# Weights of the first stage loaded in paced pieces, and rows loaded earlier in a transformer layer on eight cores

## What was changed

In the first stage the tile of x and its row of cosines and sines become one load of 1 MB and 64 KB, the two small constants are asked for first, and the norm weights come already spread over 128 partitions. The weights of K and V come in four pieces each, with a semaphore for each piece, so that a matmul waits for its own quarter; the 16 pieces of Q follow two per tile, behind the rotary table of tiles 0 to 7.

In the second stage the y tiles get four semaphores. For parts 1 and 2, y tiles 0 and 1 are loaded at the end of the gate and up products of the pass before, into blocks 2 and 3 of the norm tile; tiles 2 and 3 at that pass's last down product, and x behind them. Part 0 loads all four y tiles ahead of x. The norm tile is laid out by row tile (`ln4`), not by column chunk. The x1 rows that the down product is added to are loaded a whole block of columns at once: in passes 0 and 1 into the same four buffers as before, at step s = 2 of the block that needs them; in pass 2 one block ahead into 16 buffers in `hm`, where there were 4. The W tokens beside the norms go from 4, 2 and four times 1 to 6, 3 and four times 2.

```diff
-    o = [("E", "loadx", pt, 0, 0)] + [("E", "loady", pt, k, 0) for k in range(2)] + [("W", 6)]
+    o = [("E", "loady", pt, k, 0) for k in range(0 if pt.n == 0 else 2, 4)]
+    o += [("E", "loadx", pt, 0, 0), ("W", 6 if pt.n == 0 else 2)]
     for k in range(4):
         for h in range(2):
             o += [("P", "ytr", pt, k, h), ("E", "ytr", pt, k, h)]
-        if k < 2:
-            o.append(("E", "loady", pt, k + 2, 0))
...
-    o += [("W", 4), ("E", "sq", pt, 0, 0), ("E", "ln", pt, 0, 0), ("W", 2)]
+    o += [("W", 6), ("E", "sq", pt, 0, 0), ("E", "ln", pt, 0, 0), ("W", 3)]
...
-        o.append(("W", 1))
+        o.append(("W", 2))
...
+    o += [("E", "x1", ps, cb, 0) for cb in range(ps.ne)]
...
+            if s == 2 and cb and cb + ps.ne - 1 < 4:
+                o.append(("E", "x1", ps, cb + ps.ne - 1, 0))
...
+    return o + [("E", "loady", nxt, k, 0) for k in range(2)] + down_order(ps, NF)
...
-                        s.dma_start(xb[0][:], xp[ORD[0] * 128:(ORD[0] + 1) * 128, :]).then_inc(ldx[0], 16)
                         s.dma_start(idb[:], idb_in).then_inc(res, 16)
                         s.dma_start(cvr[:], cvals[None, :].broadcast_to([128, 2])).then_inc(res, 16)
-                        s.dma_start(xb[1][:], xp[ORD[1] * 128:(ORD[1] + 1) * 128, :]).then_inc(ldx[1], 16)
-                        s.dma_start(nwr[:, 0:128], knw[None, :].broadcast_to([128, 128])).then_inc(nwl, 16)
-                        s.dma_start(nwr[:, 256:384], qnw[None, :].broadcast_to([128, 128])).then_inc(nwl, 16)
                         for i, p in enumerate(ORD):
                             if i >= 2:
                                 s.wait_ge(tbk, i - 1)
-                            s.dma_start(csb[i % 2][:], cs[p * 128:(p + 1) * 128, :]).then_inc(ldc[i % 2], 16)
-                            if i >= 2:
                                 s.wait_ge(aap, i - 1)
-                                s.dma_start(xb[i % 2][:], xp[p * 128:(p + 1) * 128, :]).then_inc(ldx[i % 2], 16)
+                            s.dma_start(xb[i % 2][:], xp[p * 128:(p + 1) * 128, :]).then_inc(ldx[i % 2], 16)
+                            if i == 0:
+                                for k in range(2):
+                                    s.dma_start(nwr[:, k * 256:k * 256 + 128],
+                                                nws_in[:, k * 128:(k + 1) * 128]).then_inc(nwl, 16)
...
-                        p.dma_start(wkb[:], wk).then_inc(lwk, 16)
-                        p.dma_start(wvb[:], wv).then_inc(lwv, 16)
-                        for g in range(G):
-                            p.dma_start(wqb[g][:], wq[g]).then_inc(lwq[g], 16)
+                        def piece(dst, src, k, done):
+                            p.dma_start(dst[:, k * 2048:(k + 1) * 2048],
+                                        src[:, k * 2048:(k + 1) * 2048]).then_inc(done, 16)
+
+                        for k in range(4):
+                            piece(wkb, wk, k, lwk[k])
+                        for k in range(4):
+                            piece(wvb, wv, k, lwv[k])
...
-                            p.wait_ge(ldc[i % 2], 16 * (i // 2 + 1))
+                            p.wait_ge(ldx[i % 2], 16 * (i // 2 + 1))
...
+                            if i < 8:
+                                for k in (2 * i, 2 * i + 1):
+                                    piece(wqb[k // 4], wq[k // 4], k % 4, lwq[k // 4])
...
+                                if parts and c % 4 == 0:
+                                    t.wait_ge(parts[c // 4], 16)
...
-                def x1_chunk(i):
-                    cb, k = divmod(i, p.ntl)
-                    q = q0 + i
-                    if q >= 4:
-                        s.wait_ge(ost[q % 4], 16 * (q // 4))
-                    s.dma_start(B.xr[q % 4][:], x1d[(r0 + k) * 128:(r0 + k + 1) * 128, cb * 512:(cb + 1) * 512]) \
-                        .then_inc(lxr[q % 4], 16)
-
                 if kind == "loadx":
-                    if p.n < 3:
-                        for i in range(4):
-                            if r0:
-                                s.wait_ge(ost[i], 4 * q0)
-                            s.dma_start(B.xr[i][:], bo[None, i * 512:(i + 1) * 512].broadcast_to([128, 512])) \
-                                .then_inc(ldbo, 16)
                     if r0:
                         s.wait_ge(fap, r0)
                         s.wait_ge(ftr, 2 * r0)
@@ -663,31 +658,47 @@
                     for k in range(4):
                         s.dma_start(p.x1(k), xp[2 * (r0 + k) * 128:(2 * (r0 + k) + 1) * 128, 0:C]) \
                             .then_inc(ldx1, 16)
+                    if p.n < 3:
+                        for i in range(4):
+                            if r0:
+                                s.wait_ge(ost[i], 4 * q0)
+                            s.dma_start(B.xr[i][:], bo[None, i * 512:(i + 1) * 512].broadcast_to([128, 512])) \
+                                .then_inc(ldbo, 16)
                 elif kind == "loady":
                     r = r0 + a
                     s.wait_ge(yst[0], 16 * (2 * r + 2))
                     s.wait_ge(yst[1], 16 * (2 * r + 2))
-                    if a >= 2:
-                        s.wait_ge(ytr, 2 * (r - 1))
-                    s.dma_start(p.row(a), yd[r]).then_inc(ldy[r % 2], 16)
+                    if p.n == 3:
+                        if a >= 2:
+                            s.wait_ge(ytr, 2 * (r - 1))
+                    elif r0:
+                        if a < 2:
+                            s.wait_ge(um, p.n * NF)
+                        else:
+                            s.wait_ge(dmm, q0)
+                    s.dma_start(p.yrow(a), yd[r]).then_inc(ldy[a], 16)
+                elif kind == "x1":
+                    if p.ne == 2:
+                        s.wait_ge(um, (p.e0 + p.ne) * NF)
+                    elif a == 0:
+                        s.wait_ge(bia, r0 + p.ntl)
+                    if a == 0:
+                        for k in range(4):
+                            s.wait_ge(xst[k], 16 * (p.e0 + p.ne))
+                    for k in range(p.ntl):
+                        r = r0 + k
+                        d, n = p.chunk(a, k)
+                        if n:
+                            s.wait_ge(p.ost(a, k), 16 * n)
+                        s.dma_start(d, x1d[r * 128:(r + 1) * 128, a * 512:(a + 1) * 512]).then_inc(p.lx(a, k), 16)
                 elif kind == "o" and a == 3:
                     r = r0 + b
                     s.wait_ge(oev, q0 + 12 + b + 1)
                     s.dma_start(x1d[r * 128:(r + 1) * 128, :], p.x1(b)).then_inc(xst[b], 16)
-                elif kind == "rad" and a == 0:
-                    s.wait_ge(bia, r0 + p.ntl)
-                    for k in range(4):
-                        s.wait_ge(xst[k], 16 * (p.e0 + p.ne))
-                    for i in range(3):
-                        x1_chunk(i)
                 elif kind == "d":
-                    i = a * p.ntl + b
-                    q = q0 + i
-                    s.wait_ge(dev, q + 1)
-                    s.dma_start(out[(r0 + b) * 128:(r0 + b + 1) * 128, a * 512:(a + 1) * 512], B.xr[q % 4][:]) \
-                        .then_inc(ost[q % 4], 16)
-                    if i + 3 < 4 * p.ntl:
-                        x1_chunk(i + 3)
+                    s.wait_ge(dev, q0 + a * p.ntl + b + 1)
+                    s.dma_start(out[(r0 + b) * 128:(r0 + b + 1) * 128, a * 512:(a + 1) * 512], p.chunk(a, b)[0]) \
+                        .then_inc(p.ost(a, b), 16)
...
+                def ln_block(k):
+                    return ln2f[:, k * 2048:(k + 1) * 2048]
+
+                def ln_blocks(k):
+                    return ln_block(k).rearrange("p (c t) -> p c t", c=CC)
+
+                def y_row(k):
+                    return ln_block(k + 2) if k < 2 else row_of(k)
+
+                ln4 = ln2f[:].rearrange("p (k z) -> p k z", k=4)
+                parts = [Part(n, x1_of, row_of, y_row,
+                              lambda c, k: ln_blocks(k)[:, c, :],
+                              lambda k, h: ln_blocks(k)[:, 8 * h:8 * h + 8, :],
+                              lambda c, k: ln_blocks(k)[:, c, :],
+                              lambda k, h: ln_blocks(k)[:, 8 * h:8 * h + 8, :],
+                              lambda c: ln4[:, :, c * 128:(c + 1) * 128]) for n in range(3)]
...
+                for ps in passes[0:2]:
+                    ps.chunk = lambda cb, k, n=ps.n: (B.xr[k][:], 4 * n + cb)
+                    ps.lx = lambda cb, k: lxr[k]
+                    ps.ost = lambda cb, k: ost[k]
+                passes[2].chunk = lambda cb, k: (hm[:, (cb % 2 * 8 + k) * 1024:(cb % 2 * 8 + k + 1) * 1024]
+                                                 .bitcast(F32), cb // 2)
+                passes[2].lx = lambda cb, k: lxe[cb % 2 * 8 + k]
+                passes[2].ost = lambda cb, k: oxe[cb % 2 * 8 + k]
```

(78 more changed lines are left out.)

3 lines of the change are left out of this document (1 added, 2 removed).

## What the kernel has to compute

```python
# attention: H=16 heads of 128, G=4 key/value groups, causal, with rotary embedding
q = rope(rmsnorm(x @ Wq.T)); k = rope(rmsnorm(x @ Wk.T)); v = x @ Wv.T
att = 50 * tanh((q @ k.T) / sqrt(128) / 50)        # causal
y = softmax(att) @ v
x1 = x_in + y @ Wo.T + bo
# FFN: DFF = 5504, shared and top-2-of-8 expert low-rank terms (rank 8)
gate = h @ W_gate + lora(h) + experts(h);  up = h @ W_up + lora(h) + experts(h)
hidden = silu(gate) * up
out = x1 + hidden @ W_down + lora(hidden) + experts(hidden)
```

## Baseline

| what | value |
|---|---|
| time, median of 3 runs | 3766.63 us (3761.7 to 3770.98) |
| profiled execution, its own time | 3781.06 us |
| span of its slowest core (core 2) | 3779.5 us |
| TensorE busy | 3360.6 us, 89% of the span |
| ScalarE busy | 1610.0 us, 43% |
| VectorE busy | 1039.9 us, 28% |
| mean granted TensorE clock of the eight cores | 0.943 to 0.951 |
| chain of work that ended last | PE 68%, DMA 6%, issue 3%, DVE 3%, ACT 2% |

### Its profile

One profiled execution on the slowest core, in us unless ns is written; L12 is line 12 of the kernel. 1 busy time (PEld: TensorE's weight loads), 2 busy tenths in 40 slices (PEclk: granted clock), 3 DMA queues, 4 the chain that ended last, 5 costly groups with the idle time before them and its releaser, 6 DMA issues.

```text
span 3779.5 us, 58910 instructions; the slowest of 8 cores (3747.8 to 3779.5 us)
## 1 busy us (share of the span) xinstructions
PE 3360.6 (89%) x18993; PEld 1639.4 (43%) x19348; DVE 1039.9 (28%) x2161; ACT 1610.0 (43%) x3401; POOL 292.7 (8%) x578
## 2 busy tenths in 40 slices
PE   1999996688999998968999999968899999999887
PEld 0444443344444444434444444434444444444333
DVE  0777874234222211023111110023321111110000
ACT  0755444756666665546666665546210000000000
POOL 0100000000111110000111111000000000000000
PEclk8999997589999999989999999989899999999998
DMA  9423213255666668764666667866654444444563
GB/s 175 136 74 82 77 53 76 70 118 124 117 112 117 117 110 140 131 154 109 114 110 116 110 118 124 146 146 153 126 110 75 80 72 82 72 74 81 110 118 90
DMA packets 119874, 408.06 MB, mean 108 GB/s; under 512 B 13728, under 2 KB 26528, under 8 KB 110624
## 3 DMA queue, kind: packets, MB, share of 16 engines
q0 software_dynamic: 68256, 264.02, 43.0%
q1 hardware_dynamic: 51328, 140.24, 12.5%
HBM read 617.86 MB, written 50.33 MB: 177 GB/s over the span
## 4 chain that ended last, share of the span: by engine, by line
PE 68%; DMA 6%; issue 3%; DVE 3%; ACT 2%; another core or an unknown queue 1%; SPq 0%; ACTq 0%; DVEq 0%; POOLq 0%
PE pb L955 31%; PE pb L988 14%; PE pb L1249 8%; PE pb L1233 5%; PE pb L889 5%; DMA xr<-x1d 2%; PE pb L960 2%; DMA out<-xr 2%; ACT qe L1161 2%; DMA hm<-yd 2%; DVE fst L761 1%; PE pb L970 1%; PE pb L925 1%; PE pb L1243 1%
## 5 line engine op out<-in xcount | busy, mean ns | idle before, releaser
L1151 ACT ACTIVATE qe<-pb 128x512 f32<-128x512 f32 x1088 | 649.5, 597 | 789.8 <-PE pb L1233 697.5
L955 PE MATMUL pb<-ln2f,ring 128*128 128x512 bf16 x4002 | 967.6, 379 | 6.9 <-issue 0.2
L1161 ACT ACTIVATE qe<-qe 128x512 bf16<-128x512 f32 x1088 | 676.5, 622 | 2.3 <-DVE qe L1182 2.3
L955 PEld LDWEIGHTS pb<-ln2f,ring 128*128 128x128 bf16 x4128 | 382.5, 98 | 379.9
L1249 PE MATMUL pb<-vt,qe 128*128 128x129 bf16 x4352 | 439.9, 229 | 114.0 <-ACT qe L1161 82.6
L1249 PEld LDWEIGHTS pb<-vt,qe 128*128 128x128 bf16 x4352 | 307.9, 101 | 449.8 <-issue 355.6
L1233 PE MATMUL pb<-qe,kf 128*128 128x512 bf16 x1026 | 411.7, 404 | 17.7 <-DVE vsb L1212 9.0
L988 PE MATMUL pb<-ring,hm 128*128 128x512 bf16 x1328 | 340.2, 386 | 24.7 <-DVE xr L845 21.8
L723 ACT ACTIVATE tg<-pb 128x512 f32<-128x512 f32 x172 | 101.9, 592 | 581.4 <-PE pb L960 581.4
L831 DVE SCALAR_TENSOR_TENSOR sg<-tg,pb 128x512 f32<-128x512 f32 x172 | 118.2, 687 | 840.4 <-ACT tg L723 840.4
L955 PE MATMUL pb<-hm,ring 128*128 128x512 bf16 x1376 | 311.0, 379 | 0.9 <-DVE wT L818 0.9
(11 more groups left out here) (124 smaller groups left out, 2665.1 us busy)
## 6 DMA issues: line engine op xcount, KB each, us to landing
ring<-wgu POOLq DMA_DIRECT2D x258, 544.0 KB, 6.0
ring<-wd POOLq DMA_DIRECT2D x132, 512.0 KB, 6.1
xb<-xp SPq DMA_DIRECT2D x32, 1024.0 KB, 6.5
ring<-wo POOLq DMA_DIRECT2D x64, 512.0 KB, 6.8
hm<-xp SPq DMA_DIRECT2D x16, 1024.0 KB, 12.9
x1d<-hm SPq DMA_DIRECT2D x16, 1024.0 KB, 11.0
xr<-x1d SPq DMA_DIRECT2D x64, 256.0 KB, 6.2
out<-xr SPq DMA_DIRECT2D x64, 256.0 KB, 7.0
```

Of the source, the lines that this page charges most:

```text
L955: t.matmul(pt.wide(pb[bank][:, 0:512]), w[:, c * 128:(c + 1) * 128], pt.rhs(c), start=(c == 0), stop=False)
L1151: a.activation(tsb[n % 3], pb[SBK[n % 2]][:, 0:512], ACT.Tanh, scale=SCALE_IN).then_inc(tnh, 1)
L1161: a.activation(esb[n % 6], tsb[n % 3], ACT.Exp, scale=50.0).then_inc(ex, 1)
```

## Timing with the edit

Change in run time: -3.6%.

The changed kernel is faster: the ratio of its time to that of before is 0.964, 95% interval 0.962 to 0.966. Before took 3766.1 us (median of 4 runs), the changed kernel 3628.6, 3634.1 and 3632.0 us, so 134 us went. In some runs of every kernel the four cores of a die (0 to 3 or 4 to 7) had a lower clock for no reason of the kernel's (one more run of the changed kernel took 3836 us), and such runs and dies are left out here and in the experiments.

The account below looks back on a forecast made before the run. The prediction took TensorE to bound the kernel, counting its time idle or at a lower clock. Terms of 45, 47, about 20 and 50 us summed to 162 us off, giving 3605 us, range 3560 to 3665.

Parts of the forecast that it names:

- the starts of the parts: Starts of the three parts: y tiles 0 and 1 already there, waits for y shrink; 50 us off.
- The last pass: Pass 2, down product and very end: waits on loads and stores and lost clock go; together 47 us off.
- three block ends: Pass 2, ends of column blocks: 12.5 us lost at each, removed three times by buffers filled a block ahead; 37 us.
- the very end: After pass 2's last matmuls: a load and two stores of some 5 us follow each other; about 10 us go.
- The down products of the first two passes: Passes 0 and 1: their waits for the down product's evacuation go; about 20 us off.
- The start: First stage: weights in pieces with Q later let K and V of the first tiles run; 45 us off.
- strongest case for a slower kernel: Part starts and first stage: VectorE waiting for x holds attention, Q pieces delay x, ScalarE limits; near 3790 us; slower 0.03.
- More attention steps beside the norms: Norms of the second stage: added attention steps only move work; priced at nothing.

## Review

### Why the prediction was right

The forecast was 3605 us with a range of 3560 to 3665 us; 3632 us came, 134 us less than before where 162 had been summed. Its mechanisms were those that acted. The sizes held less well: two terms came out 4 and 8 us larger than forecast and one 2 to 8 us smaller, and the starts of the parts, 50 us forecast, brought 26 to 36 us. Some of these misses cancelled in the sum, which was luck.

The main cause of the gain is the loading of the x1 rows, to which the down product is added, a block of columns ahead. Before, three of them were loaded ahead into four buffers, and from the fourth on an addition waited for a load that itself waited for a store from the same buffer: on the slowest core 28 of the 64 additions had such a wait, 116.1 us together, and TensorE waited 51.6 us for them. With that order put back in the new kernel it took 3715.6 us instead of 3632.0, 84 us more. At the end of a column block in the last pass, 32 us held 89 matmuls before and 150 after the change, at a granted clock of 0.80 and then 1.00, and 91 with the old order put back.

Point by point:

- *The last pass, 47 us forecast.* Its down product went from 362.0 to 322.1 us and the time from the last matmul to the end from 15.7 to 4.3 us: 51 us. The forecast took 12.5 us for each of three block ends, 37 us, and 10 us for the very end; 40 and 11 us came.
- *The down products of the first two passes, 20 us forecast.* 14.9 and 13.4 us went, 28 together. The forecast took the wait for the additions alone, and that held: TensorE's idle time in these stretches fell by 10 and 9 us. Left out was its busy time, which fell by another 5.0 and 4.5 us, with the clock at 0.98 before and 1.00 after and with some ten matmuls less of 1400. How much of it is the clock's was not separated.
- *The start, 45 us forecast.* The second stage began 37 us earlier, and with the first stage put back the kernel took 43 us more. The forecast said that all weights were ahead of the small loads and the x tiles. The trace shows which of these counted: not the first x tile, which was there at 6.8 us, but the norm weights, which GpSimd waited for until 63.9 us; the rotary table hung on them (and on the cosines, 11.8 us more), and on the table the request for the third x tile, at 78.1 us. In the changed kernel the norm weights were there at 20.1 us, and this chain was gone. With the first stage put back the waits for the norm weights (59.3 us) and the third x tile (51.9 us) returned. Whether asking for the small loads early would have been enough, without pieces of weights, no run shows. The Trainium skill's page "DMA: Bandwidth & Descriptors", section "Issuing engines are not separate DMA queues", says that transfers asked for by different engines share the same 16 DMA engines and interleave. The trace agrees: x tiles are asked for by SyncE and weights by GpSimd, and yet the second x tile was there only at 37.3 us before, when all weights were asked for at once, and at 25.9 us after.
- *The starts of the parts, 50 us forecast.* This is the step that was mis-sized. It brought 26 us net by stage, and 34 us by putting it back (36 us in the mean over the cores): 17 of the 54.6 us ahead of part 0's first y transpose (the first stage has the other 37), less 12.7 us behind it, and 57.2 us of waits for y at parts 1 and 2, less 35.5 us behind them. Not all of the 12.7 us is loss: with the old numbers of attention steps beside the norms, 4.8 us of it stood in the stretch behind instead. TensorE's own wait for y fell as forecast, from 69.1 to 12.7 us. But 4 MB of x and 1 MB of bias rows still can't be asked for before the last down matmul, and they are now waited for by VectorE, 19.05 us in one place, in order and ahead of the masks that attention needs; TensorE ran on for some microseconds and then stood 15.5 us. The forecast had described this, x behind y and VectorE standing in order in its wait for x with attention's masks behind it, as its strongest case for a slower kernel, and had left it out of the likeliest sum. With VectorE's wait moved 12 projection steps later, that wait of 15.5 us became one of at most 4.8 us and the kernel took 3623 us, 9 us less (7 us by the stretches). The other 7 to 17 us of the shortfall in this term were not isolated; that x and the bias rows behind it arrive when they do is the most likely reason, argued and not shown. Whether bias rows ahead of x, as they were before, would shorten the wait was not run.
- *More attention steps beside the norms, nothing forecast.* With the old numbers of steps the kernel took 3629 to 3633 us: nothing.

By stage the terms came to 37, 80 and 26 us, 143 in all against 162. That is for the means of the cores in two profiled executions; the times of the slowest cores differ by 134. Put back one at a time, the three parts cost 84, 43 and 34 us, 161 together. That this is more than the 134 of the whole proves no interplay of the parts: measured by the ratio to the kernel before on each occasion they cost 78, 37 and 27 us, 142 together. Of the 43 us some 9 stand in part stretches in which the kernel with the old first stage has no other instructions, and they are left unexplained.

### What to carry to other kernels

Where a buffer is filled, added to and stored again, count the transfers that follow each other in it before the engine behind it can go on. In the last pass more buffers, in a place that is free by then (the hidden activations'), took 51 us off; in the first two passes the same four buffers, with all four loads of a block asked for ahead of its end instead of three, were enough for 28 us. When a load is drawn forward, look at what waits for the next load in the same group, and put that wait as late as its data is needed: an engine that waits in order holds everything behind it, here the masks of another stage. A DMA engine that is busy at the start doesn't mean that the order of loads is free: here two loads of 64 KB of norm weights, the second of them there at 64 us, beside 12 MB of weights, held back a request for x, and a start with another order, smaller pieces and merged loads was worth some 40 us, with the DMA share at 0.91 and 1.03.

### What the runs showed of the hardware

The clock came back with the waits. In the window of a column block's end, TensorE was granted 0.80 with 10 us of idle time in 32, and 1.00 with none; the mean over the kernel rose from 0.943 to 0.951 on the eight cores to 0.962 to 0.970. Full speed there is 2.4 GHz, and the 35 empty us at the start show 0.50, its level of 1.2 GHz. So waits of some microseconds cost more than themselves: in the down product of the last pass 26.7 us of idle time went, and with the same matmuls 13.1 us of busy time as well, at a mean clock of 0.95 and then 1.00. With the old order of the x1 loads put back, the busy time was 334.3 us again and the clock 0.95.

A load of 1 MB of x at the start of a part took 12.9 us to land before (median of 16) and 15.1 us after, although the load itself was not changed: y tiles are now asked for ahead of it, but that this is the reason is not shown. And the 16 Q pieces of 512 KB in the paced first stage took 18.7 us each to land (median), where pieces of the same size take 6.5 us later in the kernel.
